# Re-planned head and step orders in a one-core AdaLN, linear-attention and sparse-FFN kernel on Trainium2

## The chip, the cores and the metric

The kernel runs on one core of one Trainium2 chip. The metric is the device time of one execution in microseconds. The engines are TensorE (PE in the profile, its weight loads PEld), VectorE (DVE), ScalarE (ACT), GpSimd (POOL) and the sync engine (SP), which here only issues transfers. An engine works through its own instruction list in order and waits on semaphores for the others.

## What is computed

Rows are 128 blocks of 32; a row has 256 values. In short, with `x` of shape (128, 32, 256):

```python
w    = cond_weights[itok]                       # one 32x32 matrix per block
c    = einsum('bct,bcd->bdt', x, w)             # the condition
q,k,v = phi(c @ Wq.T), phi(c @ Wk.T), c @ Wv.T  # phi(z) = elu(z) + 1
out  = q*cumsum(k*v) / (q*cumsum(k) + 1e-9)     # sums along the 32 rows of a block
x    = x + out @ Wout.T * 16**-0.5
h2   = x @ W.T + scale_b * (x @ A_b.T) @ B_b.T  # an adapter for every block
h    = silu(h2 @ w_gate) * (h2 @ w_up)          # 1024 wide
h    = keep the 2 largest magnitudes of every 4
y    = x + h @ w_down
```

## The kernel before, in words

The 4096 rows are worked in 8 tiles of 512 (`TILES`, `NT`), with features on the partitions. Every float32 product is made of three matmuls in fp32r (`split_product`, L444): both operands are divided into a high and a low part, and lo x hi, hi x lo and hi x hi are summed in PSUM. ScalarE makes the high part of an operand by a cast, VectorE the low part by a subtraction (`cond_lo`, `attn_lo`, `x1_lo_part`, `h2_lo_part`, `sparse_lo_part`). Weights are divided in the same way, once, by `split_weight(n)` on both engines; the list `SPLITS` (L285) has qkv in two halves (0, 1), w_out (2), w_ada (3), lora A and B (4, 5), gate and up (6 to 9), w_down (10, 11).

A tile goes through these stages. `cond(t)`: 16 small float32 matmuls of the rows with block-diagonal condition matrices (for tile 0, `first_cond_group`: 64 matmuls of 32 x 32 blocks in four groups, each with a gather of its own). `project(t, name)`: six products (k0, q0, k1, q1, v0, v1), six matmuls each. The phi terms on ScalarE (an exponential and a relu), their sum, scans, products and a ratio on VectorE, whose inverse ScalarE makes by a logarithm and an exponential (`guess_inverse`). `out_proj` and `residual`; `lora_in`, `mask_lora` and `adapted`, which give h2. Then `gate_up(i, b)` for eight blocks (12 matmuls each), `silu_gate`, `hidden`, `magnitude`, the selection of 2 of 4 (`select_compare`, `_count`, `_rank`, `_keep`), and `down(i, m)` in two halves of 24 matmuls. All exponentials need one activation table and silu another, so ScalarE reloads its table when it changes between them (`exp_ln_set`, `silu_set`).

The order of all this is written out by hand, for each of TensorE, ScalarE and VectorE, as lists of calls: `head()`, `step_1()`, `step_2()`, `step_3()`, `step(i)` for i = 4 and 5, `late_step(6)` and `last_step()`. Step i runs the FFN of tile i beside the attention of tiles i+1 and i+2. The head runs the attention of tiles 0, 1 (`AHEAD`) and part of 2 (`NEXT`) and the gate and up products of tile 0.

PSUM has 8 banks: `front_ps` 0 and 1, `gate_ps` 2 and 3, `up_ps` 4 and 5, `down_ps` 6 and 7. The tables `BANK...` (L64 to L72) say which bank a product of the attention stages uses; tiles 0, 1 and 2 have tables of their own, as the FFN banks are still free then. Before a bank is written again TensorE waits for its last reader (`freed`, `BANK_BEFORE...`).

Ahead of tile 0's condition TensorE runs 18 dummy matmuls of 384 columns (`keep_warm`, L452) while the gathers are under way. The row numbers of the gathers come in by `fidx` (tile 0) and `cidx` (tiles 1 and later). The gathered matrices of tile 1 and later are written to a scratch tensor `w_sel` and read back as block diagonals (`load_bdiag`). SP issues most loads in one order (L364 to L391), ScalarE's own queue starts with w_qkv and three small tables for the adapters (L1146 to L1150), and GpSimd issues the gathers.

Of the kernel before, what the change touches and what calls it, by code (L numbers as in the profile page):

```python
# [17 lines left out]
def adaln_attn_ffn(  # L18
# [80 lines left out]
    with ctx:  # L99
# [6 lines left out]
        def sem(name):  # L106
            return ctx.enter_context(nc.semaphore(name))
# [125 lines left out]
        def front_banks(t, *names):  # L233
# [15 lines left out]
        qkv_in, wo_in, wproj_in, gate_in, up_in, wd_in = (  # L249
            sem(f"{n}_in") for n in ("qkv", "wo", "wproj", "gate", "up", "wd"))  # L250
# [35 lines left out]
            (raw_qkv[:, 0], qkv_hi[:, 0], qkv_lo[:, 0], qkv_in, 16),  # L286
            (raw_qkv[:, 1], qkv_hi[:, 1], qkv_lo[:, 1], qkv_in, 16),
# [34 lines left out]
        def _(sp):  # L322
# [54 lines left out]
            sp.dma_start(raw_wa, w_ada.rearrange("(h p) n -> p h n", p=P)).then_inc(wproj_in, 16)  # L377
            sp.wait_ge(ahead_out, 16)
            load_bdiag(1)
            sp.dma_start(raw_la, lora_a.rearrange("(h p) n -> p h n", p=P)).then_inc(wproj_in, 16)  # L380
            sp.dma_start(raw_lb, lora_b).then_inc(wproj_in, 16)
# [61 lines left out]
        def _(pe):  # L443
# [8 lines left out]
            def keep_warm(ps, n, emptied=None):  # L452

                pe.wait_ge(idle_ready, 1)
                if emptied is not None:
                    pe.wait_ge(*emptied)
                for _ in range(n):
                    nc.tensor.matmul(ps, idle[:, 0:P], idle[:, GRP * C:], start=True, stop=True)

            def cond(t):  # L460
# [3 lines left out]
                for h in range(KH):  # L464
                    pe.wait_ge(*(freed(t - 1, f"cond{h}") if t <= NEXT else freed(t - 2, f"ada{h}")))
# [6 lines left out]
            def first_cond_group(g):  # L472
# [5 lines left out]
                for h in range(KH):  # L478
# [9 lines left out]
            BANK_BEFORE_AHEAD = {"k0": "k0", "q0": "q0", "k1": "k1", "q1": "v0", "v0": "v1", "v1": "q1"}  # L488
            BANK_BEFORE_NEXT = {"k0": (AHEAD, "q0"), "q0": (AHEAD, "k1"), "k1": (AHEAD, "q1"), "q1": (NEXT, "k0"),
                                "v0": (0, "ada0"), "v1": (0, "ada1")}  # L490

            def project(t, name):
# [5 lines left out]
                elif t == AHEAD:  # L498
                    pe.wait_ge(*freed(t - 1, BANK_BEFORE_AHEAD[name]))
# [32 lines left out]
            def lora_in(t):  # L532
                if is_first(t):
                    pe.wait_ge(w_ready, PROJ_SPLIT)
                    pe.wait_ge(*freed(t + 1, "k0"))
# [6 lines left out]
            def adapted(t):  # L542
# [9 lines left out]

                from_x1(0)
# [81 lines left out]
            def step_1():  # L635
                cond(3)
                gate_up(1, 1)
                gate_up(1, 2)
                project(3, "k0")
                project(3, "q0")  # L640
                down(0, 0)
                project(3, "k1")
                project(3, "q1")
                gate_up(1, 3)
# [10 lines left out]
                down(1, 0)  # L655

            def step_2():
                cond(4)
                gate_up(2, 0)
# [3 lines left out]
                gate_up(2, 2)  # L663
                project(4, "k1")
                project(4, "q1")
                gate_up(2, 3)
                project(4, "v0")
                project(4, "v1")
                gate_up(2, 4)
                gate_up(2, 5)  # L670
                out_proj(3)
                down(1, 1)
                gate_up(2, 6)
# [5 lines left out]
            def step_3():  # L679
# [13 lines left out]
                gate_up(3, 6)  # L693
                out_proj(4)
                down(2, 1)
                lora_in(4)
                gate_up(3, 7)
# [1108 lines left out]
```

## Time and profile before

| | |
|---|---|
| median of 3 runs | 430.2 us (430.03 to 431.24) |
| profiled execution, own time | 430.15 us |
| its span, first to last instruction | 428.4 us |
| TensorE busy | 417.3 us (97%) |
| TensorE weight loads busy | 344.0 us (80%) |
| VectorE busy | 392.4 us (92%) |
| ScalarE busy | 249.6 us (58%) |
| GpSimd busy | 15.9 us (4%) |

The busy time of an engine is the union of its instructions' spans. Matmuls are pipelined: each has a span of 0.39 us in the table while the next starts 0.23 us later, so short gaps between them don't show as idle time; starts of successive matmuls do. The granted clock of TensorE is a share of 2.4 GHz, as far as changes of it are recorded: 0.50 is 1.2 GHz. The whole execution has a mean of 0.992.

### The profile page before, as it was taken

The page shows a single profiled execution, that of the slowest core. Times are in us where ns is not written, and L with a number is a line of the kernel's source. Part 1 is how long each engine was busy: PE and PEld are TensorE (multiplying, and loading weights), DVE is VectorE, ACT ScalarE, POOL GpSimd, SP SyncE. Part 2 cuts the span into 40 slices and gives each one's busy share as a digit, 9 for nine tenths or more (in the row PEclk, how much of TensorE's full clock was granted, in tenths as well). Part 3 has the DMA queues.
Part 4 walks back from the last instruction along what each step waited for, and adds up shares of the span by engine and source line. Part 5 has one row for each costly group of instructions (what it writes and reads, how often), then busy time and mean ns, then how long its engine had stood idle before and what let it go on. Part 6 is the DMA issues. An engine that isn't in the chain of part 4 may idle for free.

```text
span 428.4 us, 5361 instructions
## 1 busy us (share of the span) xinstructions
PE 417.3 (97%) x1946; PEld 344.0 (80%) x1946; DVE 392.4 (92%) x487; ACT 249.6 (58%) x373; POOL 15.9 (4%) x21
## 2 busy tenths in 40 slices
PE   7889999999999999999999999999999999999995
PEld 4777878888888888888888888888888888888875
DVE  2599999999999899999999998998999999978996
ACT  2577675556746694657725887266861846525441
POOL 5100000000010000100000100010000100100010
PEclk9699999999999999999999999999999999999999
DMA  5794100040003400204000340203002200200023
GB/s 137 216 359 154 38 0 2 0 148 6 0 3 49 147 9 0 36 14 155 2 0 1 59 144 0 87 16 48 0 2 98 37 15 0 33 17 0 2 18 81
DMA packets 18186, 22.82 MB, mean 53 GB/s; under 512 B 5600, under 2 KB 11280, under 8 KB 18160
## 3 DMA queue, kind: packets, MB, share of 16 engines
q1 hardware_dynamic: 15312, 17.46, 12.6%
q0 software_dynamic: 2144, 4.18, 6.8%
q10 hardware_dynamic: 704, 0.85, 0.8%
q8 instruction: 15, 0.25, 0.2%
q14 instruction: 11, 0.09, 0.1%
HBM read 14.16 MB, written 8.32 MB: 52 GB/s over the span
## 4 chain that ended last, share of the span: by engine, by line
PE 79%; DVE 5%; issue 1%; ACT 0%; DVEq 0%
PE low_ps L447 14%; PE low_ps L448 14%; PE low_ps L449 14%; PE high_ps L447 12%; PE high_ps L448 12%; PE high_ps L449 12%; PE low_ps L467 2%; DVE hid L1406 1%; DVE hid L1357 1%; DVE early L1414 1%; DVE phi_ahead L1378 1%; DVE inner L1374 1%; DVE sparse L1414 0%; DVE phi_ahead L1385 0%; DVE phi_ahead L1397 0%
## 5 line engine op out<-in xcount | busy, mean ns | idle before, releaser
L886 ACT ACTIVATE silu<-low_ps 128x512 f32<-128x512 f32 x64 | 37.7, 595 | 29.4 <-PE low_ps L449 29.3
L447 PE MATMUL high_ps<-h_lo,up_hi 128*128 128x512 f32 x128 | 49.9, 390 | 0.6 <-DVE hid L1357 0.6
L447 PE MATMUL low_ps<-h_lo,gate_hi 128*128 128x512 f32 x128 | 50.3, 393 | 0.0
L449 PE MATMUL low_ps<-h_hi,gate_hi 128*128 128x512 f32 x128 | 49.8, 389 | 0.0
L448 PE MATMUL low_ps<-h_hi,gate_lo 128*128 128x512 f32 x128 | 49.8, 389 | 0.0
L449 PE MATMUL high_ps<-h_hi,up_hi 128*128 128x512 f32 x128 | 49.8, 389 | 0.0
L448 PE MATMUL high_ps<-h_hi,up_lo 128*128 128x512 f32 x128 | 49.8, 389 | 0.0
L447 PE MATMUL high_ps<-sparse,wd_hi 128*128 128x512 f32 (+1 forms) x120 | 45.9, 383 | 0.3 <-DVE sparse L1414 0.3
L448 PE MATMUL high_ps<-sparse,wd_lo 128*128 128x512 f32 (+1 forms) x120 | 45.8, 382 | 0.0
L449 PE MATMUL high_ps<-sparse,wd_hi 128*128 128x512 f32 (+1 forms) x120 | 45.8, 382 | 0.0
L1357 DVE TENSOR_TENSOR hid<-silu,high_ps 128x512 f32<-128x512 f32 x64 | 42.7, 678 | 3.3 <-PE high_ps L449 2.7
L895 ACT ACTIVATE mag<-hid 128x512 f32<-128x512 f32 x64 | 38.7, 629 | 7.4 <-DVE hid L1357 7.2
L1406 DVE SCALAR_TENSOR_TENSOR hid<-phi_ahead,hid 128x512 f32<-128x512 bf16 (+1 forms) x68 | 40.2, 653 | 0.2
L447 PE MATMUL low_ps<-xc_lo,early 128*128 128x512 f32 x96 | 38.5, 401 | 1.6 <-DVE xc_lo L1242 1.3
L910 ACT CAST sparse<-hid 128x1024 fp32r<-128x1024 f32 (+1 forms) x32 | 31.8, 996 | 12.4 <-DVE hid L1406 12.2
L448 PE MATMUL low_ps<-xc_hi,early 128*128 128x512 f32 x96 | 38.3, 399 | 0.0
L449 PE MATMUL low_ps<-xc_hi,early 128*128 128x512 f32 x96 | 38.3, 399 | 0.0
L1414 DVE TENSOR_TENSOR sparse<-hid,sparse 128x1024 fp32r<-128x1024 f32 (+1 forms) x32 | 36.5, 1152 | 1.7 <-ACT sparse L910 1.6
L870 ACT CAST xc_hi<-x 128x512 fp32r<-128x512 f32 x16 | 9.5, 618 | 36.1 <-DVE x L1318 36.1
L447 PEld LDWEIGHTS high_ps<-h_lo,up_hi 128*128 128x128 f32 x128 | 24.0, 188 | 6.0 <-DVE hid L1357 1.0
L447 PEld LDWEIGHTS low_ps<-h_lo,gate_hi 128*128 128x128 f32 x128 | 24.0, 188 | 5.3 <-DVE h_lo L1345 0.5
L449 PEld LDWEIGHTS low_ps<-h_hi,gate_hi 128*128 128x128 f32 x128 | 24.0, 188 | 5.0
(161 smaller groups left out, 893.5 us busy)
## 6 DMA issues: line engine op xcount, KB each, us to landing
xcol<-in_x_cols SPq DMA_DIRECT2D x8, 512.0 KB, 4.9
out_y<-x SPq DMA_DIRECT2D x7, 512.0 KB, 3.3
out_y<-y POOLq DMA_DIRECT2D x7, 512.0 KB, 6.2
xrow<-in_x_rows SPq DMA_DIRECT2D x6, 512.0 KB, 3.5
hid<-in_w_gate SPq DMA_DIRECT2D x1, 1024.0 KB, 7.0
hid<-in_w_up SPq DMA_DIRECT2D x1, 1024.0 KB, 8.9
mag<-in_w_qkv ACTq DMA_DIRECT2D x1, 768.0 KB, 5.0
xrow<-in_x_rows SPq DMA_DIRECT2D x2, 256.0 KB, 5.7
```

Of the source, the lines that this page charges most:

```text
L447: nc.tensor.matmul(ps, w_hi, v_lo, start=start and n == 0, stop=False)
L448: nc.tensor.matmul(ps, w_lo, v_hi, start=False, stop=False)
L449: last = nc.tensor.matmul(ps, w_hi, v_hi, start=False, stop=stop and n == len(terms) - 1)
L467: last = nc.tensor.matmul(front_bank(t, f"cond{h}")[:, P * g:P * (g + 1)], rows(t)[:, g, P * h:P * (h + 1)], blocks(t)[:, g, :], start=Tru ...
L870: nc.scalar.copy(x1_hi[:, h], x1[:, h]).then_inc(x1_hi_made, 1)
L886: nc.scalar.activation(silu[:, b % 2], gate_ps[:, b % 2], ACT.Silu).then_inc(silu_made, 1)
L895: nc.scalar.activation(mag[:, m, j], hid[:, m, j], ACT.Abs).then_inc(mag_made, 1)
L910: nc.scalar.copy(sparse_hi[:, pair, columns(c)], hid[:, m, pair, columns(c)]).then_inc(sparse_hi_made, 1)
L1357: nc.vector.tensor_tensor(hid[:, m, j], silu[:, b % 2], up_ps[:, b % 2], ALU.mult).then_inc(hid_made, 1)
L1374: nc.vector.tensor_tensor(inner[:, :, cols], pairs[:, :, 0, cols], pairs[:, :, 1, cols], ALU.is_ge).then_inc(sel_step, 1)
L1406: nc.vector.scalar_tensor_tensor(hid[:, m, j, cols], rank, bound, hid[:, m, j, cols], op, ALU.mult).then_inc(sparse_made, 1)
L1414: nc.vector.tensor_tensor(sparse_lo[:, pair, cols], hid[:, m, pair, cols], f32(sparse_hi[:, pair, cols]), ALU.subtract).then_inc(sparse_re ...
```

## The change

Matmuls, casts and vector operations that do the computation are the same in number and shape. What differs:

- **Dummies.** 20 in place of 18 at the start, and 4, 4, 1 and 3 behind the four groups of tile 0's condition; the last of these reports the second half of the condition as made.
- **Loads.** `cidx` goes from SP's queue to the head of ScalarE's, w_qkv behind it in two halves with a semaphore each. The three adapter tables go from ScalarE's queue to SP's. On SP, w_out, w_ada, lora A, lora B and the tables follow the last group of tile 0; tile 1's rows come after the write of its gathered matrices.
- **Splits.** w_out is divided before tile 0's condition is read (ScalarE) and before its residue (VectorE), w_ada and lora A and B right behind it; the adapter masks on VectorE stand between the two halves of that residue.
- **Banks.** Tile 2's condition uses banks 2 and 3 (before 0 and 1), tile 0's output products banks 2 and 3, tile 1's k0 and q1 banks 0 and 1; the waits follow. `cond(2)` runs before tile 1's projections.
- **Orders.** The lists of all steps are in a new order on the three engines. ScalarE's head loads its tables exp, silu, exp, silu (before: exp twice, then silu), as `guess_inverse(1)` comes after the first `silu_gate`.

The core of the diff (the lists of ScalarE and VectorE for the steps, and those of TensorE for steps 1 to 3, are left out; they are reorderings of the same kind as `step`):

```diff
-                  "out0": 0, "out1": 1, "xa": 2, "ada0": 0, "ada1": 1}
-    BANK_AHEAD = {"cond0": 0, "cond1": 1, "k0": 2, "q0": 4, "k1": 5, "q1": 3, "v0": 6, "v1": 7,
+                  "out0": 2, "out1": 3, "xa": 2, "ada0": 0, "ada1": 1}
+    BANK_AHEAD = {"cond0": 0, "cond1": 1, "k0": 0, "q0": 4, "k1": 5, "q1": 1, "v0": 6, "v1": 7,
-    BANK_NEXT = {"cond0": 0, "cond1": 1, "k0": 4, "q0": 5, "k1": 3, "q1": 4, "v0": 0, "v1": 1,
+    BANK_NEXT = {"cond0": 2, "cond1": 3, "k0": 4, "q0": 5, "k1": 3, "q1": 4, "v0": 0, "v1": 1,
...
             sp.dma_start(fidx[:], first_idx).then_inc(first_idx_in, 16)
             load_first_xrow()
-            sp.dma_start(cidx[0:BPT, 0:1], cond_idx[BPT:2 * BPT]).then_inc(idx_in, 16)
-            sp.dma_start(cidx[0:REST, 1:2], cond_idx[2 * BPT:B]).then_inc(idx_in, 16)
             load_last_group()
-
-            sp.wait_ge(first_cond_in[GRP - 2], 16)
-            load_xrow(1)
             sp.dma_start(raw_wo, w_out.rearrange("(h p) n -> p h n", p=P)).then_inc(wo_in, 16)
+            sp.dma_start(raw_wa, w_ada.rearrange("(h p) n -> p h n", p=P)).then_inc(wproj_in, 16)
+            sp.dma_start(raw_la, lora_a.rearrange("(h p) n -> p h n", p=P)).then_inc(wproj_in, 16)
+            sp.dma_start(raw_lb, lora_b).then_inc(wproj_in, 16)
+            sp.dma_start(aidx[:], adapter_idx.to_broadcast([P, B])).then_inc(tables_in, 16)
+            sp.dma_start(lscale[:], lora_scale).then_inc(tables_in, 16)
+            sp.dma_start(lid[:], lora_id).then_inc(tables_in, 16)
+
             sp.wait_ge(gather_ahead_in, 16)
             sp.dma_start(w_sel[BPT:2 * BPT], gathered).then_inc(ahead_out, 16)
+            load_xrow(1)
...
-            def keep_warm(ps, n, emptied=None):
+            def keep_warm(ps, n, last=None):
...
                 for _ in range(n):
-                    nc.tensor.matmul(ps, idle[:, 0:P], idle[:, GRP * C:], start=True, stop=True)
+                    dummy = nc.tensor.matmul(ps, idle[:, 0:P], idle[:, GRP * C:], start=True, stop=True)
+                if last is not None:
+                    dummy.then_inc(last, 1)
...
                 for h in range(KH):
-                    pe.wait_ge(*(freed(t - 1, f"cond{h}") if t <= NEXT else freed(t - 2, f"ada{h}")))
+                    pe.wait_ge(*(freed(0, f"cond{h}") if t == AHEAD else freed(0, "kv"[h] + "0") if t == NEXT
+                                 else freed(t - 2, f"ada{h}")))
...
-                    if g == GRP - 1:
+                    if g == GRP - 1 and h == 0:
                         last.then_inc(cond_made, 1)
...
             def step(i):      # TensorE
                 gate_up(i, 3)
                 gate_up(i, 4)
-                gate_up(i, 5)
                 out_proj(t)
-                gate_up(i, 6)
                 down(i - 1, 1)
                 lora_in(t)
+                gate_up(i, 5)
+                gate_up(i, 6)
                 gate_up(i, 7)
...
             def head():       # TensorE
-                keep_warm(warm_ps, 18)
+                keep_warm(warm_ps, 20)
                 first_cond_group(0)
+                keep_warm(warm_ps, 4)
                 first_cond_group(1)
+                keep_warm(warm_ps, 4)
                 first_cond_group(2)
+                keep_warm(warm_ps, 1)
                 first_cond_group(3)
+                keep_warm(warm_ps, 3, last=cond_made)
                 project(0, "k0")
                 project(0, "v0")
                 project(0, "q0")
                 project(0, "k1")
+                cond(1)
                 project(0, "v1")
-                cond(1)
                 project(0, "q1")
+                cond(2)
                 project(1, "k0")
                 project(1, "q0")
-                cond(2)
                 project(1, "k1")
                 project(1, "q1")
                 project(1, "v0")
-                out_proj(0)
                 project(1, "v1")
                 project(2, "k0")
+                out_proj(0)
+                project(2, "q0")
+                project(2, "k1")
                 lora_in(0)
-                project(2, "q0")
+                project(2, "q1")
                 adapted(0)
-                project(2, "k1")
-                project(2, "q1")
+                gate_up(0, 0)
                 project(2, "v0")
                 project(2, "v1")
-                gate_up(0, 0)
                 gate_up(0, 1)
...
-            act.dma_start(raw_qkv, w_qkv.rearrange("(h p) n -> p h n", p=P)).then_inc(qkv_in, 16)
+            act.dma_start(cidx[0:BPT, 0:1], cond_idx[BPT:2 * BPT]).then_inc(idx_in, 16)
+            act.dma_start(cidx[0:REST, 1:2], cond_idx[2 * BPT:B]).then_inc(idx_in, 16)
             exp_ln_set()
-            act.dma_start(aidx[:], adapter_idx.to_broadcast([P, B])).then_inc(tables_in, 16)
-            act.dma_start(lscale[:], lora_scale).then_inc(tables_in, 16)
-            act.dma_start(lid[:], lora_id).then_inc(tables_in, 16)
+            for k in range(KH):
+                act.dma_start(raw_qkv[:, k], w_qkv[P * k:P * (k + 1)]).then_inc(qkv_in[k], 16)
+
             def head():       # ScalarE
                 split_weight(0)
                 split_weight(1)
+                split_weight(2)
                 cond_hi(0)
-                exp_ln_set()
+                split_weight(3)
+                split_weight(4)
+                split_weight(5)
                 phi_terms(0, 0)
...
             def head():       # VectorE
                 idle_operand()
                 first_rows()
-                adapter_masks()
                 split_weight(0)
                 split_weight(1)
+                split_weight(2)
                 cond_lo(0, 0)
+                adapter_masks()
                 cond_lo(0, 1)
+                split_weight(3)
+                split_weight(4)
+                split_weight(5)
                 phi_sum(0, 0)
```

## Rows read from the trace of the kernel before

**Rows 1.** Busy time by stage: us, then PE, PEld, DVE, ACT, POOL, clock, DMA, GB/s
```profile
15.88:85.97 70.09, 67.40 (x306) 54.74 (x304) 68.17 (x85) 44.92 (x74) 0.00 (x0) 0.99 0.29 99
...
87.68:395.70 308.02, 308.02 (x1401) 256.52 (x1400) 290.88 (x344) 187.01 (x274) 7.31 (x6) 1.00 0.17 39
395.70:428.40 32.70, 28.20 (x145) 23.69 (x144) 27.82 (x51) 11.17 (x18) 1.20 (x1) 1.00 0.17 33
```

**Rows 2.** TensorE's waits: waited for, us in total, times, longest
```profile
PE low_ps L447 <- DVE sparse L1245: 1.5, 1, 1.5
...
PE low_ps L447 <- DVE sparse L1414: 1.1, 1, 1.1
```

**Rows 3.** Timeline of TensorE's head: start, us, engine, line, operation
```profile
1.21 5.93 PE L458 MATMUL high_ps<-idle 128*128 128x384 bf16 x18 [1.21 <-DVE idle L1655]
...
8.55 0.42 PE L481 MATMUL low_ps<-silu,xrow 32*128 32x32 f32 x8 [1.42 <-DMA silu<-in_cond_w,frow]
...
11.82 0.76 PE L447 MATMUL low_ps<-xc_lo,early 128*128 128x512 f32 x1 [1.28 <-DVE xc_lo L1242]
...
17.08 0.47 PE L447 MATMUL high_ps<-xc_lo,early 128*128 128x512 f32 x1
...
21.29 1.95 PE L467 MATMUL low_ps<-bdiag,x 128*128 128x128 f32 x16
...
22.99 0.48 PE L447 MATMUL high_ps<-xc_lo,early 128*128 128x512 f32 x1
```

**Rows 4.** Busy time by stage around the change of clock (seventh figure: granted clock)
```profile
10.40:17.20 6.80, 5.52 (x20) 4.27 (x17) 1.98 (x3) 3.41 (x5) 1.45 (x4) 0.50 0.80 223
...
17.60:21.00 3.40, 3.40 (x16) 2.79 (x15) 3.32 (x4) 1.96 (x4) 0.00 (x0) 1.00 0.68 195
```

**Rows 5.** Weight loads: one tile's (ns, min/median/max), and one of the timeline
```profile
L481 PEld LDWEIGHTS low_ps<-silu,xrow x32: 181/187/187, 8.5 to 10.0; 32*128 32x128 f32 x32
...
12.39 0.33 PEld L449 LDWEIGHTS low_ps<-xc_hi,early 128*128 128x128 f32 x1
```

**Rows 6.** Timeline of ScalarE and VectorE in the head
```profile
10.37 0.59 ACT L826 CAST xc_hi<-low_ps 128x512 fp32r<-128x512 f32 x1 [3.02 <-PE low_ps L481]
...
11.46 1.28 ACT L810 ACT_TABLE_LOAD   x1
...
15.88 0.69 DVE L1252 SCALAR_TENSOR_TENSOR phi<-guess,phi 128x512 f32<-128x512 f32 x1 [3.60 <-ACT phi L846]
...
24.19 0.67 DVE L1234 TENSOR_TENSOR early<-mag,early 128x512 fp32r<-128x512 f32 x1
...
40.15 0.42 DVE L1234 TENSOR_TENSOR lb_lo<-mag,lb_hi 128x256 fp32r<-128x256 f32 x1
...
85.28 0.69 DVE L1345 TENSOR_TENSOR h_lo<-low_ps,h_hi 128x512 fp32r<-128x512 f32 x1
```

**Rows 7.** Timeline of the issues on SP and GpSimd
```profile
4.11 3.79 SPq L343 DMA_DIRECT2D silu<-in_cond_w  x4
...
5.86 0.94 POOL L413 DMA_INDIRECT silu<-in_cond_w,frow  x1 [0.31 <-issue]
8.46 1.47 POOL L418 DMA_INDIRECT y<-in_cond_w,cidx  x1 [1.65 <-DMA cidx<-in_cond_idx]
...
13.71 0.33 SPq L374 DMA_DIRECT2D w_sel<-y  x1
...
17.14 1.74 SPq L353 DMA_DIRECT2D bdiag<-w_sel  x4
```

**Rows 8.** The page's DMA issues: count, KB each, median us from issue to landing
```profile
bdiag<-w_sel SPq DMA_DIRECT2D x24, 16.0 KB, 2.7
mag<-in_w_out SPq DMA_DIRECT2D x1, 256.0 KB, 4.9
...
fidx<-in_first_idx SPq DMA_DIRECT2D x1, 2.5 KB, 1.8
...
scalars<-in_lora_id ACTq DMA_DIRECT2D x1, 0.5 KB, 5.7
```

More of the change, by code:

```diff
@@ L248, in adaln_attn_ffn @@
         tables_in = sem("tables_in")
-        qkv_in, wo_in, wproj_in, gate_in, up_in, wd_in = (
-            sem(f"{n}_in") for n in ("qkv", "wo", "wproj", "gate", "up", "wd"))
+        qkv_in = [sem(f"qkv_in{k}") for k in range(KH)]
+        wo_in, wproj_in, gate_in, up_in, wd_in = (sem(f"{n}_in") for n in ("wo", "wproj", "gate", "up", "wd"))
         w_hi_ready = sem("w_hi_ready")
@@ L638, in step_1 @@
                 gate_up(1, 2)
+                gate_up(1, 3)
                 project(3, "k0")
                 project(3, "q0")
-                down(0, 0)
                 project(3, "k1")
                 project(3, "q1")
-                gate_up(1, 3)
+                down(0, 0)
                 project(3, "v0")
@@ L655, in step_1 @@
                 down(1, 0)
+                gate_up(2, 0)
             def step_2():
                 cond(4)
-                gate_up(2, 0)
                 gate_up(2, 1)
@@ L692, in step_3 @@
                 gate_up(3, 5)
-                gate_up(3, 6)
                 out_proj(4)
@@ L696, in step_3 @@
                 lora_in(4)
+                gate_up(3, 6)
                 gate_up(3, 7)
@@ L729, in late_step @@
                 gate_up(i, 3)
+                out_proj(t)
                 gate_up(i, 4)
-                out_proj(t)
                 gate_up(i, 5)
+                gate_up(i, 6)
+                lora_in(t)
+                gate_up(i, 7)
                 down(i - 1, 1)
-                lora_in(t)
-                gate_up(i, 6)
-                gate_up(i, 7)
                 adapted(t)
@@ L1468, in step_1 @@
                 k_scan(3, 1)
+                hidden(1, 6)
+                hidden(1, 7)
+                kv_scan(3, 1)
                 h2_lo_part(2)
                 ratio_terms(3)
-                hidden(1, 7)
                 ratio(3)
@@ L1476, in step_2 @@
                 select_compare(1, 1)
-                hidden(2, 0)
                 select_count(1, 1)
                 phi_sums(4, 0)
-                k_scan(4, 0)
-                hidden(2, 1)
+                hidden(2, 0)
                 select_rank(1, 1)
                 select_keep(1, 1)
+                phi_sums(4, 1)
+                hidden(2, 1)
+                k_scan(4, 0)
                 hidden(2, 2)
+                kv_product(4)
+                attn_lo(3)
+                kv_scan(4, 0)
+                sparse_lo_part(1, 1, 0)
                 hidden(2, 3)
-                sparse_lo_part(1, 1, 0)
-                phi_sums(4, 1)
-                kv_product(4)
-                hidden(2, 4)
-                attn_lo(3)
-                select_compare(2, 0)
                 sparse_lo_part(1, 1, 1)
                 residual(3)
+                kv_scan(4, 1)
+                hidden(2, 4)
+                select_compare(2, 0)
+                x1_lo_part(3)
+                hidden(2, 5)
+                hidden(2, 6)
                 select_count(2, 0)
-                x1_lo_part(3)
+                k_scan(4, 1)
+                mask_lora(3)
                 select_rank(2, 0)
-                kv_scan(4, 0)
+                xa_lo_part(3)
                 select_keep(2, 0)
-                hidden(2, 5)
-                mask_lora(3)
-                k_scan(4, 1)
-                xa_lo_part(3)
                 sparse_lo_part(2, 0, 0)
                 sparse_lo_part(2, 0, 1)
-                hidden(2, 6)
-                kv_scan(4, 1)
+                hidden(2, 7)
                 ratio_terms(4)
@@ L1590, in late_step @@
                 select_compare(i - 1, 1)
+                ratio(t)
+                hidden(i, 0)
+                hidden(i, 1)
                 select_count(i - 1, 1)
-                hidden(i, 0)
-                ratio(t)
+                attn_lo(t)
                 select_rank(i - 1, 1)
-                hidden(i, 1)
                 hidden(i, 2)
-                attn_lo(t)
                 select_keep(i - 1, 1)
@@ L1684, in head @@
                 k_scan(0, 1)
-                split_weight(2)
+                kv_product(0, 1)
                 cond_lo(1)
-                kv_product(0, 1)
                 phi_sum(0, 3)
@@ L1734, in head @@
                 hidden(0, 5)
-                hidden(0, 6)
-                split_weight(10)
+                select_count(0, 0)
                 mask_lora(1)
```

386 lines of the change are left out of this document (188 added, 198 removed).

## The prediction

> **What bounds the kernel now.** I read the busy times by stage first, then TensorE's waits, then the timeline of the head. From 87.68 to 395.70 us TensorE is busy for 308.02 of 308.02 us [rows 1]. That stretch holds 1320 matmuls of 512 columns and five conditions of 16 small ones (21.29 to 22.99 in [rows 3], 1.75 us each): (308.02 - 8.75) / 1320 = 0.2267 us a matmul, so there is no gap in it, and no order of the same matmuls can shorten it. VectorE is busy for 290.88 us there and has 17 us to spare [rows 1].
>
> What can move is the two ends. In the head VectorE is the bound: from its first phi sum (15.88) to the end of tile 1's second h2 residue (85.97) it is busy for 68.17 of 70.09 us [rows 1, 6], while TensorE waits for it, longest before tile 1's k0 (1.5 us) [rows 2]. Ahead of that lies a stretch at half speed. TensorE has 18 dummies (0.32 us each, the 1.2 GHz pace), then 1.4 us of waiting for the first gather, then 64 small condition matmuls, and its clock is granted 0.50 from 10.4 to 17.2, 1.00 after [rows 3, 4]. The weight loads say the same: 187 ns between 8.5 and 10.2, 333 ns at 12.4 [rows 5]; so the chip went to 2.4 GHz at the end of the dummies and fell back behind the small matmuls. The first 12 projections took 17.08 - 11.82 = 5.26 us instead of 12 x 0.2267 = 2.72.
>
> The tail (395.70 to the end) is a VectorE chain: 27.82 us busy of 32.70, and the last selections hold TensorE up by 1.1 us [rows 1, 2].
>
> **The change part by part.** The profiled execution took 430.15 us (span 428.40 and 1.75 around it); the median of the three timings is 430.2, so I work from 430.15.
>
> *Dummies.* Two more in front cost nothing: they end by 7.8, the first condition waits for its gather until 8.55 [rows 3]. The 12 between the groups do cost, because all groups follow without a wait in the trace, so their data were there. At 2.4 GHz a dummy is half of the 0.32 row, 0.16 us. Nine stand before the first half of the condition: 1.44 us, so k0 starts at 11.82 + 1.44 = 13.3. If the clock has fallen they cost up to 0.32, 2.9 us. Three more delay the second half; its residue is ready at about 14.1 against 12.3, so k0's second half waits 0.3. k0 then ends near 14.9, and the first phi sum, which came 1.43 us behind k0's last matmul pitch (15.88 - 11.82 - 6 x 0.438), stands at 16.2: 0.3 later than before.
>
> What they give is the clock. If it holds, 12 projections win 2.54 us; with the delay of 1.44 + 0.3 TensorE is 0.8 ahead when it comes to tile 1. If it falls anyway, nothing is won and the dummies are paid at the slow pace.
>
> *Index loads and weights.* The condition indices go first on ScalarE's queue, the qkv weights behind them, about 1 us later; these have until 13.3. SP has two issues less before the last group, whose four issues take 3.79 us [rows 7]: with the first index at 0.76 + 1.8 [rows 8] and 1.0 us for the first register load they run 3.6 to 7.4. Then seven issues of about 0.47 us: w_out at 7.4, the tables last, at 10.2. w_out must be divided before ScalarE reads the condition, at 10.37 + 1.44 = 11.8 [rows 6]. By the row of 4.9 us [rows 8] it lands at 12.3, 1.0 us late with its division; but that row stood behind 512 KB of rows. By 256 KB at the 223 GB/s of [rows 4] plus 1.8 us it lands at 10.3; I take 10.3, since now only small loads run ahead of it. The tables have 832 KB ahead of them in all, 3.7 us at 223 GB/s from 8: they land at about 12. VectorE's adapter masks, now between the two halves of the condition's residue, come up at 13.2 and find them.
>
> *Projection weights behind tile 0's condition.* Four splits (w_out, w_ada, both lora) stand at 24.19 to 40.15 in the saturated stretch [rows 6], 0.67 us for the wide and 0.42 for the narrow ones, less the 0.07 by which the next one overlaps: 2 x 0.60 + 2 x 0.35 = 1.9 us. They move to before 16.2, where VectorE is idle for 3.6 us now. On ScalarE the same casts (2.0 us) end before k0 is ready for the exponential if the weights land by 13; each us later is a us on k0's phi.
>
> *Tile 2's condition in banks of its own,* so that it runs before tile 1's projections and not behind q0: it fills the 1.5 us in which TensorE waits for tile 1's residue [rows 2]. It needs tile 1's blocks earlier. The gather starts at 7.1 instead of 8.46, when POOL is free; it took 13.71 - 8.46 = 5.25 to land, the write to memory 17.14 - 13.71 = 3.43, and the four block loads 1.74 of issue and 2.7 of landing [rows 7, 8]: 7.1 + 5.25 + 3.43 + 1.74 + 2.7 = 20.2, or 19.8 from the last issue's start. TensorE comes to the condition at 13.3 + 0.3 + 24 x 0.2267 = 19.0 and waits 0.8 to 1.2 us. This is covered: before gate_up(0,0) it has 132 matmuls and two conditions, 13.3 + 0.3 + 1.0 + 29.9 + 3.5 = 48.0, and VectorE's residue of h2 is not ready before 48.7.
>
> *Orders.* The head gets one pair of activation-table loads more around guess_inverse(1) and loses one load, 1.28 us each [rows 6]; ScalarE is busy for 44.92 of 70.09 us there [rows 1], which hides it; if not, 2.6 us. The steps' new orders remove and add no matmul; walked through with the durations of the rows, every block has its hidden product and its residue 1 to 5 us before TensorE asks. I take 0, with a bound of 1 us either way. The tail's last selections wait as before for the block that TensorE ends at 395.70, so its 32.7 us move as a whole; at best the 1.1 us wait goes.
>
> *The sum.* VectorE sets the head, so the gain is read there: -0.3 (first phi sum later) + 1.9 (four splits out of the stretch) + 1.9 (its own idle time, 70.09 - 68.17) - W, the waits that the new order brings. W lies between 0 and 1.9; walking the new order through I meet 0.4 us for the fourth exponential of tile 1 and as much for tile 0's late phi and guesses: 0.8. Gain 2.7: **430.15 - 2.7 = 427.4**, own range 426.4 to 428.5.
>
> **The rivals.**
> 1. *The clock falls as before* (the dummies don't do what they say). For it: TensorE still idles from about 7.5 to 8.55 and its small matmuls still stand between the dummies; and once down, the clock stayed down through the dense projections from 11.82 to 17.2 [rows 3, 4]. Against it: before, nothing but idle time and small matmuls stood between the last dummy and the fall. Then the dummies behind 10.4 and the small matmuls run at half pace, k0 starts near 14.4 and takes 0.438 us a matmul, the first phi sum stands near 18.3, and the sum is -2.4 + 1.9 + 1.9 - 0.8 = 0.6: 429.6.
> 2. *Tile 1's blocks come late.* The gather now runs beside 768 KB of weights that are issued just ahead. Against it: the one in the trace had as much beside it (w_out's 256 KB and 512 KB of rows), but issued just behind, so I leave it at 5.25. If the weights hold it up by their own time at 223 GB/s (3.4 us), tile 1's condition waits more than 3 us, v1 and q1 behind it are late for kv_product and for the fourth phi sum by 2 to 2.5 us, and the gain is 0.4: 429.8. The Trainium skill, "DMA: Bandwidth & Descriptors", section "Issuing engines are not separate DMA queues", speaks for this rival: loads from any issuing engine run on the same 16 DMA engines and interleave, and by that rule the gather shares its time with the weights on SP's queue, so the 3.4 us and the 0.4 of gain would stand. The trace doesn't settle it: its gather overlapped other loads only in its second part.
> 3. *Slower: the tables stop VectorE.* The three table loads moved from an early place on ScalarE's queue to the end of SP's, and the adapter masks that wait for them stand before the second half of tile 0's residue. If they take their row's 5.7 us [rows 8] from 10.2, they land at 15.9; k0's second half starts at 16.9 instead of 14.1, which eats the whole 2.7, and TensorE stands idle from 13.9 to 16.9, longer than ahead of the fall in [rows 4]; the clock then costs what it costs there, 2.5: 430.15 - 2.7 + 2.8 + 2.5 = 432.8, between 430.2 (clock kept) and that; I say 432.5. From a landing of 15.9 on nothing is left of the gain even with the clock kept, without it from about 13.5. Against it: in that row they stood behind 768 KB on their own queue, all landing in one burst.
>
> **How the numbers follow.** Forecast 0.55, rival 1 0.22, rival 2 0.08, rival 3 0.15. A difference under 0.3% (1.3 us, 428.9 to 431.4) can't be told from none. Faster: nearly all of the forecast (0.53) and some of rivals 1 and 2, which lie within 1 us of the line (0.06): 0.59. Slower: most of rival 3 and a little of orders that bring waits: 0.15. Same: 0.26. The range runs from W = 0 with the tail's 1.1 us gone (430.15 - 3.5 - 1.1 = 425.6; I take 425.9) to 430.8, which takes in rivals 1 and 2 with 1 us of new waits and leaves out rival 3.
>
> **What would show it.** Clock: granted 1.00 from 10.4 to 17.2, weight loads near 187 ns; k0's first matmul at 13.3. VectorE: first phi sum at 16.2, four splits before it, tile 1's second h2 residue ending at 83.2 instead of 85.97. TensorE: tile 2's condition before tile 1's k0, which starts by 26; no gap from there to the tail beyond 2 us in all. Wrong: a granted 0.50 anywhere between 10 and 17; k0's first matmul after 14; adapter masks waiting beyond 14; gaps in the steps.

## The result, and the profile after

The changed kernel takes 433.21 us (median of 5 runs, 432.85 to 434.64), the kernel before 430.2: a ratio of 1.0083, 95% interval [1.0065, 1.0102], so slower by about 3 us where 427.4 was forecast. The profiled execution took 433.21 us, its span 431.2, against 430.15 and 428.4. Of the 3.06 us between the two executions 2.8 lie within the span, and I follow those; the rest lies around it.

I read the head first. TensorE's timeline, first the condition and then tile 0's k0 (start, duration, engine, line, operation; in brackets the idle time ahead and what ended it):

```profile
7.93 0.42 PE L482 MATMUL low_ps<-silu,xrow 32*128 32x32 f32 x8 [1.94 <-DMA silu<-in_cond_w,frow]
8.51 0.82 PE L456 MATMUL high_ps<-idle 128*128 128x384 bf16 x4
13.38 0.47 PE L447 MATMUL low_ps<-xc_lo,early 128*128 128x512 f32 x1 [0.70 <-DVE xc_lo L1251]
13.92 0.40 PE L449 MATMUL low_ps<-xc_hi,early 128*128 128x512 f32 x1
16.23 0.49 PE L447 MATMUL low_ps<-xc_lo,early 128*128 128x512 f32 x1 [1.91 <-DVE xc_lo L1251]
```

These answer to [rows 3]. The dummies between the groups run at the fast pace and k0 starts at 13.38, but its second half stands until 16.23. VectorE's timeline of the same stretch names the reason:

```profile
15.23 0.35 DVE L1675 TENSOR_SCALAR lmask<-aidx,scalars 128x128 f32<-128x128 int32 x1 [2.00 <-DMA scalars<-in_lora_id]
15.50 0.68 DVE L1251 TENSOR_TENSOR xc_lo<-high_ps,xc_hi 128x512 fp32r<-128x512 f32 x1
16.10 0.68 DVE L1243 TENSOR_TENSOR wa_lo<-mag,wa_hi 128x512 fp32r<-128x512 f32 x1
...
18.35 0.69 DVE L1261 SCALAR_TENSOR_TENSOR phi<-guess,phi 128x512 f32<-128x512 f32 x1 [0.90 <-ACT phi L853]
```

The adapter masks come up at 13.23 and wait 2.00 us for the last of the three tables; the residue of the condition's second half stands behind them. The DMA rows of the first table and of the last (size, time from issue to landing) answer to [rows 8]:

```profile
aidx<-in_adapter_idx SPq DMA_DIRECT2D x1, 64.0 KB, 4.5
...
scalars<-in_lora_id SPq DMA_DIRECT2D x1, 0.5 KB, 4.8
```

Then the clock. Busy time by stretch, with TensorE's granted clock as the third number from the end; the third stretch runs from the first phi sum to the end of tile 1's second h2 residue and answers to [rows 1], the others to [rows 4]:

```profile
10.40:17.20 6.80, 4.18 (x45) 2.70 (x44) 3.35 (x7) 3.02 (x6) 0.00 (x0) 1.00 0.92 273
17.65:21.00 3.35, 3.35 (x10) 2.60 (x9) 2.33 (x3) 0.67 (x2) 0.00 (x0) 0.50 0.76 191
18.35:86.84 68.49, 67.40 (x305) 54.97 (x303) 66.36 (x81) 44.86 (x71) 0.00 (x0) 0.98 0.25 87
```

The clock is at 2.4 GHz through the dummies and the condition. It falls to 1.2 GHz near 17.7, behind the 1.91 us in which TensorE stood still and some 1.4 us after it had begun again. The last matmul of k0 and the first slow one:

```profile
16.80 0.40 PE L449 MATMUL low_ps<-xc_hi,early 128*128 128x512 f32 x1
...
17.76 0.63 PE L447 MATMUL low_ps<-xc_lo,early 128*128 128x512 f32 x1
```

All of k0 is at the fast pace. So the first phi sum, which needs k0, is late by the wait alone: 18.35 in place of 15.88, 2.47 us. The slow clock comes on top, in the stretch that begins there; run 1 below gives its size. That stretch is 68.49 us long in place of 70.09: 1.60 are won back. What is left, 0.87 us, is the delay at tile 3's condition. That is the first of three places where the time went; rows of TensorE's timeline, of the kernel before and then after, are tile 3's and tile 5's conditions:

```profile
87.52 1.95 PE L467 MATMUL low_ps<-bdiag,xrow 128*128 128x128 f32 x16
...
191.78 1.95 PE L467 MATMUL low_ps<-bdiag,xrow 128*128 128x128 f32 x16
```

```profile
88.40 1.95 PE L468 MATMUL low_ps<-bdiag,xrow 128*128 128x128 f32 x16
...
193.46 1.95 PE L468 MATMUL low_ps<-bdiag,xrow 128*128 128x128 f32 x16
```

The delay is 0.88 at the first and 1.68 at the second: the steps 1 and 2 added 0.80. From there it stays at 1.68 up to tile 7's condition (294.98 against 293.30). Part of the 0.80 shows as a matmul that starts 0.52 instead of 0.23 us behind the one before it, where k1 of tile 3 follows q0 directly; ScalarE's second reading of k0's bank ends at 101.34:

```profile
100.87 0.39 PE L449 MATMUL low_ps<-xc_hi,early 128*128 128x512 f32 x1
101.39 0.50 PE L447 MATMUL low_ps<-xc_lo,early 128*128 128x512 f32 x1
```

The third place is the tail. VectorE's last operations, GpSimd's issue of tile 6's adding store, and ScalarE's copy of tile 6's result, first before, then after:

```profile
412.26 1.07 ACT L917 COPY y<-high_ps 128x512 f32<-128x512 f32 x2 [2.37 <-PE high_ps L449]
...
413.88 1.20 POOL L435 DMA_DIRECT2D out_y<-y  x1 [42.33 <-ACT y L917]
...
422.73 0.68 DVE L1422 TENSOR_TENSOR y<-low_ps,x 128x512 f32<-128x512 f32 x1
...
424.78 0.42 DVE L1430 TENSOR_TENSOR y<-high_ps,y 128x256 f32<-128x256 f32 x1 [0.77 <-PE high_ps L449]
425.42 0.42 DVE L1430 TENSOR_TENSOR y<-high_ps,y 128x256 f32<-128x256 f32 x1 [0.22 <-PE high_ps L449]
```

```profile
418.79 1.07 ACT L924 COPY y<-high_ps 128x512 f32<-128x512 f32 x2
...
420.40 1.20 POOL L435 DMA_DIRECT2D out_y<-y  x1 [38.89 <-ACT y L924]
...
426.60 0.69 DVE L1431 TENSOR_TENSOR y<-low_ps,x 128x512 f32<-128x512 f32 x1 [2.11 <-DMA out_y<-y]
...
427.92 0.75 DVE L1439 TENSOR_TENSOR y<-high_ps,y 128x256 f32<-128x256 f32 x2
```

The new list of the last step has `sparse_hi_part(7, 1, 0, c=0)`, which needs the last selection, ahead of `down_out(6)`. So the copy comes 6.5 us later, the store with it, and the last sums, which reuse the buffer `y`, wait 2.11 us for the store. 426.60 - 422.73 = 3.87 is 2.19 more than the 1.68 that arrives; of this about 0.99 takes the place of waits for the last products (0.77 + 0.22 before, none now), and VectorE's end is 428.67 in place of 425.84, 1.15 beyond the 1.68. 0.88 + 0.80 + 1.15 = 2.83, the whole difference of the spans.

### The profile page after: what moved, and what is told of

The parts are those of the page before. It is cut to its first block, busy times and chain, and to the rows that moved or that the text cites. A ratio compares the mean times of both kernels' runs of the same rounds, so it can differ in the third digit from the quotient of the medians.

```text
span 431.2 us, 5391 instructions
## 1 busy us (share of the span) xinstructions
PE 418.6 (97%) x1960; PEld 343.9 (80%) x1960; DVE 392.5 (91%) x487; ACT 252.0 (58%) x374; POOL 15.3 (4%) x21
## 4 chain that ended last, share of the span: by engine, by line
PE 81%; DVE 10%; DMA 3%; issue 3%; SPq 2%; ACT 1%; DVEq 0%; POOLq 0%; ACTq 0%
PE low_ps L447 15%; PE low_ps L449 14%; PE low_ps L448 14%; PE high_ps L447 12%; PE high_ps L448 12%; PE high_ps L449 12%; PE low_ps L468 2%; DMA out_y<-y 1%; DMA scalars<-in_lora_id 1%; DVE tops L1287 1%; DVE hid L1415 1%; DVE hid L1366 1%; DVE early L1423 1%; DVE phi_ahead L1267 1%; DVE phi_ahead L1387 1%
## 5 line engine op out<-in xcount | busy, mean ns | idle before, releaser
L449 PE MATMUL low_ps<-xc_hi,early 128*128 128x512 f32 x96 | 37.8, 393 | 0.0
L448 PE MATMUL low_ps<-xc_hi,early 128*128 128x512 f32 x96 | 37.6, 392 | 0.0
L448 PEld LDWEIGHTS high_ps<-h_hi,up_lo 128*128 128x128 f32 x128 | 24.0, 188 | 5.0
```

What stands on the lines that cost most here:

```text
L448: nc.tensor.matmul(ps, w_lo, v_hi, start=False, stop=False)
L449: last = nc.tensor.matmul(ps, w_hi, v_hi, start=False, stop=stop and n == len(terms) - 1)
```

## Experiments

Each ran in 5 rounds beside the kernel before, whose median there lay between 430.02 and 430.14 us.

**1. The masks late.** The wait of the masks is taken off tile 0's path; everything else is as changed.

```diff
                 cond_lo(0, 0)
-                adapter_masks()
                 cond_lo(0, 1)
...
+                adapter_masks()
                 mask_lora(0)
```

> The changed kernel with the adapter masks on VectorE moved from between the two halves of tile 0's residue to just ahead of their first use. Theory (the three table loads, landing at 15.2, stop VectorE and through it TensorE, whose clock then falls): the wait of 1.9 us before the second half of k0 goes (it starts near 14.0 instead of 16.23), no granted 0.50 behind 17, first phi sum at 16.9 (ScalarE still waits for lora B until 14.5 and casts until 15.8) instead of 18.35, VectorE's four waits of 0.3 to 0.9 us behind it shrink: 2 to 3 us faster than the changed kernel, 430.2 to 431.2. Rival (ScalarE's casts of w_ada and lora, waiting for their weights, are what is late, and the clock falls with or without the masks): k0's first exponential stays near 17, less than 0.7 us gained, 432.5 to 433.2.

Measured: 430.41 us (430.05 to 431.55), ratio 1.0001 [0.9986, 1.0016], so 2.8 less than the changed kernel. VectorE's rows of it:

```profile
13.26 0.69 DVE L1251 TENSOR_TENSOR xc_lo<-high_ps,xc_hi 128x512 fp32r<-128x512 f32 x1
...
16.45 0.69 DVE L1261 SCALAR_TENSOR_TENSOR phi<-guess,phi 128x512 f32<-128x512 f32 x1 [0.23 <-ACT phi L853]
```

K0 starts at 13.31, the residue's second half is 2.24 us earlier, the first phi sum at 16.45 in place of 18.35, and the clock 1.00 in all of 9 to 25 us. Tile 3's condition stands at 85.92, 1.60 ahead of the kernel before and 2.48 ahead of the changed kernel. Of these 2.48, 1.90 are the earlier phi sum. The other 0.58, and the 0.34 of the masks, which here stand behind it, give an estimate of what the slow clock and its waits had cost: 0.6 to 0.9 us. The tail still waits 2.10 us for the store.

**2. Tile 6's result ahead of the last selected block.**

```diff
+                down_out(TILES - 2)
                 sparse_hi_part(TILES - 1, 1, 0, c=0)
-                down_out(TILES - 2)
```

> The changed kernel with one swap undone on ScalarE in the last step: the copy of tile 6's result stands ahead of the cast of the last tile's selected values again. Theory (the copy now waits for the last selection, so tile 6's accumulating store lands late and the last sum waits 2.1 us for it): the copy runs near 414 instead of 419, the 2.1 us wait of the last sum is gone, 1.15 us faster: 432.1. Rival (the store is late for its own reasons, as it takes about 6 us): the wait stays above 1 us, no gain over 0.3: 433.0.

Measured: 432.76 us (430.37 to 433.73), ratio 1.0052 [1.0032, 1.0071]; by the medians 0.45 less where 1.1 was expected. The wait for the store is gone from VectorE's rows, but in the profiled execution the tables came later still (k0's second half at 16.96). Executions of about the same mean clock come nearer to what was expected: 432.85 to 433.21 at 0.994 to 0.996 after (three, median 433.20), 432.01 to 432.99 at 0.995 to 0.996 here (six, median 432.19), 1.0 less. A cleaner measure is run 9.

**3. Steps with a block between q0 and k1.** `gate_up(1, 3)` and `gate_up(2, 2)` are put back between tile 3's and tile 4's projections.

```diff
                 gate_up(1, 2)
-                gate_up(1, 3)
                 project(3, "k0")
                 project(3, "q0")
+                gate_up(1, 3)
                 project(3, "k1")
```

> The changed kernel with a gate and up block put between q0 and k1 again in TensorE's lists of steps 1 and 2. Theory (k1 uses k0's bank and waits for ScalarE's two readings of it; with only q0 between, each pair loses 0.2 us, 0.4 us a step): the condition of tile 5 starts 0.8 us nearer to that of tile 3, 432.4. Rival (the 0.8 us are refill of TensorE's pipeline at changes of operand, independent of the order): no change, 433.2.

Measured: 438.49 us (434.42 to 439.5), ratio 1.0176 [1.0135, 1.0217]: a miss of the experiment. VectorE's list was left as it was and fits the other order, so TensorE met new waits: 0.89 us for the residue of tile 3's condition (96.91) and 1.85 for a hidden product (156.61). It tells nothing of the stall it was made for, only that these lists hang together.

**4. All three.**

```diff
-                adapter_masks()
...
+                down_out(TILES - 2)
...
+                gate_up(1, 3)
```

> The three edits together. Theory: the three losses lie in separate stretches and add: 2 to 3 + 1.15 + 0.8 = 4 to 5 us, 428.2 to 429.2, 1 to 2 us faster than the kernel before. Rival (what is won in the head is given back, as VectorE is the bound up to the first steps): the head's gain ends before tile 3's condition, and the sum is no more than 2 us, 431.2.

Measured: 432.08 us (431.55 to 435.5), ratio 1.0065 [1.0038, 1.0091]; missed for the reason of run 3. Runs 5 and 6 take whole lists instead.

**5. The new head with the old steps.** Run 1, with the lists of the steps and the tail of the kernel before on all three engines.

```diff
 def step(i):      # TensorE; ScalarE, VectorE and the other steps alike
                 gate_up(i, 4)
+                gate_up(i, 5)
                 out_proj(t)
+                gate_up(i, 6)
                 down(i - 1, 1)
                 lora_in(t)
-                gate_up(i, 5)
-                gate_up(i, 6)
...
```

> The changed head (dummies, loads, divided weights, tile 2's condition in its own banks), but with the adapter masks just ahead of tile 0's adapter, and the steps and the tail of the kernel before. My theory (the head is worth 1.6 us once the masks don't wait in tile 0's residue, measured at tile 3's condition in the run with the masks late; the steps' and the tail's new orders are what ate it, 0.8 and 1.15): 428.5, between 428.0 and 429.2. Rival (the head's gain is not the head's: the steps' orders only shift when VectorE's work is done, and the old ones give the 1.6 back): 430.0 to 430.8.

Measured: 428.33 us (427.91 to 428.99), ratio 0.9954 [0.9937, 0.9971]. This beats both kernels. VectorE's stretch from the first phi sum to the end of tile 1's h2 residue (84.34, so 0.06 less than the window), and TensorE's two waits between k0 and the tail:

```profile
16.05:84.40 68.35, 66.06 (x303) 53.60 (x303) 66.76 (x82) 45.04 (x72) 0.00 (x0) 1.00 0.27 93
```

```profile
19.89 2.02 PE L468 MATMUL low_ps<-bdiag,x 128*128 128x128 f32 x16 [0.90 <-issue]
...
50.07 0.47 PE L447 MATMUL low_ps<-h_lo,gate_hi 128*128 128x512 f32 x1 [1.29 <-DVE h_lo L1354]
```

From 50.07 to the tail TensorE has no wait left. From tile 3's to tile 5's condition it takes 104.26 us (85.89 to 190.15), as before; the changed kernel takes 105.06 and run 1, with the new steps, 105.02.

**6. The old head with the new steps.**

```diff
 def step(i):      # TensorE; ScalarE, VectorE and the other steps alike
-                gate_up(i, 5)
                 out_proj(t)
-                gate_up(i, 6)
                 down(i - 1, 1)
                 lora_in(t)
+                gate_up(i, 5)
+                gate_up(i, 6)
...
```

> The head of the kernel before with the new orders of the steps and the tail. My theory: slower than before by 0.8 (steps) and 1.15 (tail), 432.1. Rival (the new orders need the head's earlier start, or are made for it: worse than that sum): 433 to 435. Rival (they cost nothing by themselves): 430.2.

Measured: 432.38 us (430.4 to 433.74), ratio 1.0047 [1.0031, 1.0063]. The new orders cost 2.3 us with the old head, 2.1 with the new (runs 1 and 5): the same, so they are not a matter of where the head ends.

**7. Without the 12 dummies.** Run 5 without those between the groups.

```diff
                 keep_warm(warm_ps, 20)
                 first_cond_group(0)
-                keep_warm(warm_ps, 4)
                 first_cond_group(1)
-                keep_warm(warm_ps, 4)
...
```

> The kernel with the new head and the old steps, without the 12 dummies between the groups of tile 0's condition (the 20 in front stay). If the clock then falls as in the kernel before, k0 starts near 11.4 instead of 13.3 and takes 0.438 us a matmul. Theory (the dummies pay by the clock): the first 12 projections end 0.6 to 1.0 us later, 429.0 to 429.5. Rival (the first phi is set by ScalarE's casts, which wait for their weights until 14.2 with or without dummies, and VectorE bounds the head): no loss, 428.5; at best 0.5 faster than with them.

Measured: 429.48 us (428.51 to 429.87), ratio 0.9974 [0.996, 0.9989], 1.15 more than with them. Granted clock and start of k0 in its trace:

```profile
9.00:10.40 1.40, 0.81 (x31) 0.70 (x27) 0.17 (x1) 0.00 (x0) 1.40 (x3) 1.00 1.02 317
12.00:15.50 3.50, 2.77 (x7) 2.22 (x8) 2.42 (x5) 1.46 (x4) 0.00 (x0) 0.55 1.01 314
```

```profile
12.73 0.77 PE L447 MATMUL low_ps<-xc_lo,early 128*128 128x512 f32 x1 [2.92 <-DVE xc_lo L1247]
```

The dummies delay k0 by only 0.5 us (13.24 with them), since it waits for w_out's division either way, and without them the clock falls. They pay, by the medians: the profiled execution is the fastest of the twelve (428.51 at a mean clock of 0.996; the clock is back near 15.6), the others took 428.67 to 429.87 at 0.991 to 0.992, and run 5's slowest 428.99.

**8. Tile 1's rows later.** The 512 KB leave the time in which the tables are under way.

```diff
             sp.dma_start(w_sel[BPT:2 * BPT], gathered).then_inc(ahead_out, 16)
-            load_xrow(1)
...
             load_bdiag(1)
+            load_xrow(1)
```

> The changed kernel with one move: the load of tile 1's rows (512 KB) is issued behind the block loads of tile 1 and not at 11.5, beside the tables. Theory (the tables are late because they share the transfers with 832 KB of weights and 512 KB of rows): they land near 13 instead of 15.2, k0's second half starts near 14.1, the time is about 431.0. Rival (what stands ahead of them on their queue, the weights and the second gather, decides; the rows come behind them): still near 15, 433.2. Rival 2 (three loads of small pieces take about 4.8 us from issue whatever runs beside them): the same 433.2, with the transfers' share below 0.8 in 12 to 15 us.

Measured: 433.77 us (432.15 to 434.65), ratio 1.0076 [1.005, 1.0102]. The last table landed at 14.8 (4.4 us from its issue) where 13 was expected; the theory that the rows slow the tables by 2 us falls. It is rival 2 that fits: the transfers' share was 0.58 from 12 to 15 us, and 0.21 from 13.4 on, and the tables still took 4.4 to 4.5 us. In this trace the clock fell at about 14.3, while k0's first half ran, ahead of the 0.91 us for which TensorE waited before the second half (15.80). So the wait for the masks isn't all that can bring it down.

**9. Masks late and tile 6's result early.** Runs 1 and 2 together, to part the tail from the steps.

```diff
                 cond_lo(0, 0)
-                adapter_masks()
...
+                down_out(TILES - 2)
                 sparse_hi_part(TILES - 1, 1, 0, c=0)
-                down_out(TILES - 2)
```

> The changed kernel with the adapter masks late (430.4 by itself) and ScalarE's output of tile 6 put back ahead of the last tile's selected block. It parts the 2.1 us by which the old steps and tail beat the new ones into tail and steps. Theory (tail 1.15, steps 0.8 to 0.9): 429.2 to 429.5, and no wait on the store of y on VectorE in the tail. Rival (nothing in the tail's order counts, since only the store's own time ends the run; the 2.1 us are the steps'): 430.4.

Measured: 429.1 us (428.77 to 430.35), ratio 0.9976 [0.9963, 0.9989], and VectorE's last sums wait for TensorE alone. So the tail's swap costs 430.41 - 429.1 = 1.3, the steps, with what else is new in the tail, 429.1 - 428.33 = 0.8.

**10. The tables back on ScalarE's queue,** behind the qkv weights; the masks stay between the halves.

```diff
-            sp.dma_start(aidx[:], adapter_idx.to_broadcast([P, B])).then_inc(tables_in, 16)
...
+            act.dma_start(aidx[:], adapter_idx.to_broadcast([P, B])).then_inc(tables_in, 16)
...
```

> The changed kernel with the three table loads alone moved back to ScalarE's queue, behind the qkv weights; the adapter masks stay between the two halves of tile 0's residue. Theory (the landing of the tables is all that is wrong in the head): they land before 9, the masks cost at most their 0.3, the clock stays at 1.00, the same 430.4 as with the masks late, between 430.0 and 431.0. Rival (the masks' place itself, or the three loads on ScalarE's queue, delays the qkv weights or tile 0's condition): 431.5 to 433.2.

Measured: 432.03 us (429.75 to 435.68), ratio 1.0037 [1.0006, 1.0068], and the median hides two cases. Six executions took 429.75 to 430.30 at a mean clock of 0.997 to 1.000, as the theory has it; six took 433.75 to 435.68 at 0.982 to 0.988. The profiled one is of the second kind. Its windows and TensorE's timeline:

```profile
9.00:16.50 7.50, 7.50 (x68) 4.17 (x64) 1.97 (x4) 1.20 (x2) 0.89 (x4) 0.50 0.98 287
```

```profile
8.55 0.42 PE L479 MATMUL low_ps<-silu,xrow 32*128 32x32 f32 x8 [1.75 <-DMA silu<-in_cond_w,frow]
...
9.13 1.46 PE L453 MATMUL high_ps<-idle 128*128 128x384 bf16 x4
```

The masks no longer wait, but the first gather came at 8.55 in place of 7.93, the clock fell at about 9.1, and dummies and condition ran at half pace: four dummies took 1.46 us, not 0.82, and k0 began at 16.5. This is the prediction's rival 1 at a higher price than its 429.6: k0 was forecast near 14.4 there. It came in half of the executions of this run and in none of run 1 (0.997 to 1.000), so moving the loads made it possible; what decides is open.

**11. Four small moves on run 5:** the tables as in run 10, the masks behind tile 0's residue, tile 0's v1 ahead of tile 1's condition, tile 0's h2 residue ahead of a scan.

```diff
-                cond(1)
                 project(0, "v1")
+                cond(1)
...
-                kv_scan(1, 1)
                 h2_lo_part(0, 0)
                 h2_lo_part(0, 1)
+                kv_scan(1, 1)
```

> The new head with the old steps (428.3), and four small moves: tables on ScalarE's queue, masks behind tile 0's residue where VectorE idles 0.5, tile 0's v1 ahead of tile 1's condition (which waited 0.9 for its blocks), and tile 0's residue of h2 ahead of a scan. VectorE gains 0.3 to 1.1, TensorE's two gaps of 1.06 and 1.45 shrink by 1.06 and 0.5: 427.0 to 427.9. Rival (VectorE sets the head, whose idle time was not on the path, so that the gap ahead of the first gate only grows): 428.3.

Measured: 430.68 us (428.59 to 432.7), ratio 0.9999 [0.9973, 1.0025]. Where the clock held (five executions at 0.999 to 1.000) it took 428.59 to 428.80, no better than run 5; in the others the clock fell as in run 10. No gain, and the tables' new place lost the steadiness.

**12. The tables on ScalarE's queue, but behind its first cast.**

```diff
                 split_weight(0)
+                act.dma_start(aidx[:], adapter_idx.to_broadcast([P, B])).then_inc(tables_in, 16)
+                act.dma_start(lscale[:], lora_scale).then_inc(tables_in, 16)
+                act.dma_start(lid[:], lora_id).then_inc(tables_in, 16)
                 split_weight(1)
```

> The changed kernel with the three table loads alone moved: on ScalarE's queue, issued between its casts of the two halves of the qkv weights, so near 7.3 to 8.6 us, when the first gather has landed; the masks stay between the two halves of tile 0's residue. Theory (only the landing is wrong in the head, and it is their place at the end of SP's seven issues that makes it late): they land by 13, the masks take their 0.3, the clock is 1.00 from 9 to 17.5 in every execution, 430.4 as with the masks late, with none of the spread of the run with the tables back (430 or 434). Rival (small pieces beside 800 KB of other loads take 4.8 us wherever they are issued, so they land at 13.4 to 13.9 here): the second half waits 0.3 to 0.8, 430.5 to 431.3. Rival 2 (the masks between the halves are the trouble, not the landing): 432 to 433.2.

Measured: 430.4 us (429.58 to 432.25), ratio 1.0008 [0.9995, 1.0021], 2.8 less than the changed kernel with the masks where the change put them:

```profile
13.47 0.34 DVE L1675 TENSOR_SCALAR lmask<-aidx,scalars 128x128 f32<-128x128 int32 x1
13.73 0.68 DVE L1251 TENSOR_TENSOR xc_lo<-high_ps,xc_hi 128x512 fp32r<-128x512 f32 x1
```

The tables were issued at 6.43 to 7.73, not at 7.3 to 8.6; the profile gives no time of landing for them. No wait, and a clock of 0.997 to 1.000 in eleven of twelve executions (the twelfth 432.25 at 0.992). So the landing of the tables is the cause, not the place of the masks.

## Why the prediction was wrong, step by step

- **The step that failed** is "they land at about 12", for the tables. They landed at 15.2, and in the sum the term for the first phi sum, -0.3, became -2.47. I divided 832 KB by the 223 GB/s of [rows 4] and let the small loads come at the end of it. That left out what other engines and later issues put beside them: between 9.0 and 15.2 the transfers were busy for a share of 0.99 at 293 GB/s, an estimated 1.8 MB with the gathers and tile 1's rows, and lora B, ahead of the tables, landed only at 14.5. But bytes are not the whole of it, as run 8 shows. What the trace of before held was the load's own row, 5.7 us [rows 8]; after, the last table took 4.8, and over the other traces with the tables on SP's queue (runs 1 to 5 and 7 to 9) 4.3 to 6.0, 4.4 of them in run 8 without the 512 KB; on ScalarE's queue it took 4.8 (run 10). Why a small load takes so long there stays open: the 2.5 KB of `fidx`, issued first of all, landed in 1.9.
- **Rival 3** had the mechanism: wait of the masks, TensorE idle, clock down. I gave it 0.15, on the argument that the tables had stood behind 768 KB there. Runs 1 and 12 show the cause from two sides, each 2.8 us. That its 432.5 comes near 433.2 is luck: it priced the wait at 2.8 and the clock at another 2.5, where both together cost 2.8, of it some 0.6 to 0.9 for the clock; and it knew nothing of the 2.1 us of steps and tail, nor that the gain would be 1.7 in place of 2.7.
- **Dummies and clock: right.** k0 was forecast at 13.3 and started at 13.38, the masks came up at 13.23 (forecast 13.2), the clock was 1.00 from 10.4 to 17.2. Run 7 puts the gain at 1.15 by the medians.
- **Splits: right.** VectorE's busy time in the stretch went from 68.17 to 66.36, 1.81 for 1.9.
- **W: too small.** VectorE's idle time there was to be 0.8; it is 68.49 - 66.36 = 2.13 after and 68.35 - 66.76 = 1.59 in run 5. That 0.8, and the 0.34 of the masks, which run 5 has in the stretch, make 427.4 into 428.5; run 5 measured 428.33. The longest wait there, 0.61 us, is for ScalarE's phi ahead of the sum at 25.84. So the head is worth 1.7 us where I had forecast 2.7, once the tables are out of its way.
- **Tile 2's condition: right in time, by luck.** TensorE waits 0.90 ahead of tile 1's condition in run 5 (forecast 0.8 to 1.2) and tile 1's k0 starts at 26.2 (forecast 26). The profile names no releaser of that wait; the block loads, issued from 16.62 to 18.39, come in about then. Two terms of the forecast were off and made up for each other: the gather took 4.0 us in place of 5.25, so rival 2 didn't come about, and the write behind it 5.5 in place of 3.43.
- **The steps, "I take 0, with a bound of 1 us either way": 0.8,** within the bound, and nearly all between tile 3's and tile 5's conditions. Which of the two lists of steps 1 and 2 holds how much of it was not settled, since run 3 failed.
- **The tail, "its 32.7 us move as a whole": wrong by 1.15 to 1.3** (trace, run 9). I looked at the selections' order and overlooked that the copy of tile 6's result was now queued on ScalarE behind one of them.

Together: 433.21, less 2.8 for the tables (430.4), less 1.3 for the tail (429.1), less 0.8 for the steps (428.33).

## What to carry to other kernels

For a small load among others the row of the same load (5.7 us here) was a better price than its bytes over a bandwidth, and a wait put into an engine's list costs what everything behind it costs: here one operation of 0.35 us held up the whole kernel. Where a clock hangs on keeping TensorE busy, price a stall at its length, and the slow pace behind it at what the bound engine feels: TensorE lost half its pace for 3.3 us here, and the end came 0.6 to 0.9 later, as VectorE sets the head. When a list is reordered, follow each early release of a buffer (a copy, a store) to its next user at the far end, not only the operations that feed the bound engine.

## What the runs showed of the hardware

- The spread of one kernel's times follows the mean granted clock. The kernel before, over its 27 executions beside runs 1 to 4: 428.65 to 428.89 us at 0.996 (5 runs), 429.73 to 430.43 at 0.991 to 0.992 (14), 431.14 to 431.54 at 0.987 to 0.988 (8). Run 5 stays within 427.91 to 428.99 at 0.999 to 1.000.
- The length of TensorE's wait ahead of the first condition doesn't say whether the clock falls: 1.75 us in run 10's trace (dummies end at 6.80, gather at 8.55) and it fell at about 9.1, 2.27 in run 8's (6.0 and 8.27) and it held to about 14.3. What decides is open.
- Whether the first gathers, which GpSimd issues, are slower where ScalarE issues the small tables ahead of them is not settled: by the median of the three they took 4.4 us from issue to landing in run 10, 5.1 in run 11, 3.9 in run 6 and 5.4 in the kernel before, and 2.9 to 4.5 in the ten traces in which the tables come behind. The Trainium skill says in "DMA: Bandwidth & Descriptors", section "Issuing engines are not separate DMA queues", that loads of all issuing engines run on the same 16 DMA engines and interleave. These ranges overlap, so no run here shows what that costs a gather.
